# Another order of ScalarE's casts in the builds of right sides, and three row places with a prefetched first pair at two stage changes

**Trace summary.** The page is one execution under the profiler, slowest core; times in us unless marked ns, Lnnn a source line. Parts: engine busy times, 40 slices in busy tenths (PEclk is TensorE's granted clock), DMA queues, the critical chain, the costliest instruction groups (busy, mean ns, idle before and its releaser), DMA issues.

```text
span 6077.7 us, 79094 instructions; the slowest of 8 cores (6062.4 to 6077.7 us)
## 1 busy us (share of the span) xinstructions
PE 5599.9 (92%) x25176; PEld 2523.6 (42%) x25176; DVE 4039.3 (66%) x4815; ACT 2138.2 (35%) x3033; POOL 636.3 (10%) x796
## 2 busy tenths in 40 slices
PE   3899979999989869999999999999995999999992
PEld 1344434444434424444444444444442444444441
DVE  6777656665558866555555565555555888888865
ACT  3333343433232232222222223223223454444431
POOL 0000000110006510000000000000000122222111
PEclk8999989999999979999999999999997999999996
DMA  4323221122333352221212211222211466666666
GB/s 126 111 91 123 79 87 70 72 72 87 121 122 114 113 159 76 78 73 70 70 70 70 70 70 70 70 76 77 73 63 63 132 131 131 133 136 136 130 109 125
DMA packets 196215, 584.20 MB, mean 96 GB/s; under 512 B 23680, under 2 KB 23696, under 8 KB 195808
## 3 DMA queue, kind: packets, MB, share of 16 engines
q1 hardware_dynamic: 115200, 352.37, 17.4%
q0 software_dynamic: 76000, 209.99, 15.5%
q10 hardware_dynamic: 4608, 16.78, 0.8%
HBM read 428.06 MB, written 150.99 MB: 95 GB/s over the span
## 4 chain that ended last, share of the span: by engine, by line
PE 86%; DVE 6%; issue 4%; DMA 2%; ACT 1%; DVEq 0%; POOL 0%; SPq 0%; ACTq 0%; POOLq 0%
PE pa L472 8%; PE pa L474 8%; PE pa L476 8%; PE pc L472 8%; PE pc L476 8%; PE pc L474 8%; PE pb L472 8%; PE pb L474 8%; PE pb L476 8%; PE pd L476 4%; PE pd L474 4%; PE pd L472 4%; DVE bl L1165 2%; DVE tmp L1180 1%; ACT bh L780 1%
## 5 line engine op out<-in xcount | busy, mean ns | idle before, releaser
L897 DVE TENSOR_TENSOR rlo<-ssum,rhi 128x1024 bf16<-128x1024 f32 (+1 forms) x880 | 960.8, 1092 | 573.0 <-ACT rhi L554 572.7
L554 ACT CAST rhi<-ssum 128x1024 bf16<-128x1024 f32 (+1 forms) x880 | 786.3, 894 | 1370.4 <-PE pa L476 692.9
L883 DVE TENSOR_TENSOR ssum<-stg 128x1024 f32<-128x1024 f32 (+1 forms) x880 | 911.9, 1036 | 51.3 <-DVE rlo L897 37.4
L472 PE MATMUL pa<-bh,rhi 128*128 128x512 bf16 x2304 | 877.8, 381 | 34.4 <-DVE tmp L942 34.4
L472 PE MATMUL pb<-bh,rhi 128*128 128x512 bf16 x2304 | 874.8, 380 | 24.1 <-DVE bl L1165 24.1
L474 PE MATMUL pa<-bl,rhi 128*128 128x512 bf16 x2304 | 878.4, 381 | 0.0
L476 PE MATMUL pa<-bh,rlo 128*128 128x512 bf16 x2304 | 877.6, 381 | 0.0
L474 PE MATMUL pb<-bl,rhi 128*128 128x512 bf16 x2304 | 875.1, 380 | 0.0
L476 PE MATMUL pb<-bh,rlo 128*128 128x512 bf16 x2304 | 874.8, 380 | 0.0
L472 PE MATMUL pc<-bh,rhi 128*128 128x512 bf16 x2304 | 873.2, 379 | 0.9 <-DVE tmp L947 0.6
L476 PE MATMUL pc<-bh,rlo 128*128 128x512 bf16 x2304 | 873.2, 379 | 0.0
(11 more groups left out here) (248 smaller groups left out, 5687.2 us busy)
## 6 DMA issues: line engine op xcount, KB each, us to landing
stg<-w SPq DMA_DIRECT2D x256, 512.0 KB, 5.7
stg<-wif SPq DMA_DIRECT2D x128, 512.0 KB, 6.9
stg<-w2b SPq DMA_DIRECT2D x256, 256.0 KB, 5.4
fo_d<-tmp POOLq DMA_DIRECT2D x256, 256.0 KB, 4.4
z_d<-tmp POOLq DMA_DIRECT2D x128, 256.0 KB, 2.6
stg<-z_d POOLq DMA_DIRECT2D x64, 512.0 KB, 6.0
stg<-wgg SPq DMA_DIRECT2D x32, 512.0 KB, 5.4
stg<-woo SPq DMA_DIRECT2D x32, 512.0 KB, 6.0
```

The lines of the kernel that those rows point to most:

```text
L472: te.matmul(bk[p][:], ah, bcol(bh[p], col0 + k), start=st, stop=False, skip_group_check=cont)
L554: act.copy(out=rhi[q % RING][:, 0:n], in_=src).then_inc(S["hi"], 1)
L883: ve.tensor_tensor(ssum[m % 2][:, 0:n], quarter(s, k0), quarter(s, k1), op).then_inc(S["sum"], 1)
L897: ve.tensor_sub(rlo[q % RING][:, 0:n], src, rhi[q % RING][:, 0:n]).then_inc(S["lo"], 1)
```

**Old kernel.**

| what | value |
| --- | --- |
| time, median (lowest) | 6078.18 us (6074.67) |
| profiled execution, its span | 6079.3 us, 6077.7 us |
| TensorE matmul, VectorE, ScalarE busy | 92%, 66%, 35% |
| chain that ended last | TensorE 86%, VectorE 6%, issue 4%, DMA 2% |
| build C, 70 to 184 us | TensorE busy 57.8 of 114 us, granted clock 0.73 |
| build I, 774 to 846 us | TensorE busy 47.8 of 72 us, granted clock 0.77 |
| build O, 1738 to 1806 us | TensorE busy 47.5 of 68 us, granted clock 0.83 |
| build F, 2125 to 2240 us | TensorE busy 60.8 of 115 us, granted clock 0.72 |
| between the builds, e.g. 846 to 1426 us | TensorE busy 577 of 580 us, granted clock 1.00 |

**Task.**

```
x = x + LN(attn(LN(x)))          # x: 4 x 2048 tokens x 2048, f32
x = x + LN(ffn(LN(x)))
attn(h): i, f, g = h@Wi.T, h@Wf.T, h@Wg.T        # 2048 x 2048 each
         gate = sigmoid(f);  o = scan(a=gate, b=silu(i)*(1-gate))   # along tokens
         return (rmsnorm(o)*w * g*sigmoid(g)) @ Wo   # 2048 x 2048
ffn(h):  hid = silu(h@W1.T) * (h@W3.T)            # 8192 wide
         return fwht(hid) @ W2.T
```

**Modification.**

- In `sides` ScalarE casts the high parts 0 and 1 of a pair, then the low parts of the pair before from the two banks, then the high parts 2, 3, 4, and last the high parts 5 and 6 from the banks. All four builds of C, I, O and F take this order.
- Stages I and O use three places for row pairs in place of two (stage C keeps two, F had three). The first pair of I and of O goes to the third place, and its load is queued on SyncE before the waits for the end of the stage before. In I the third place is two tiles of `tmp` (`pair_at`).
- TensorE waits for the last read of its banks by the stage before (`eC22`) ahead of the first pair's sums, and ScalarE no longer waits for the stores `do1` and `do2` ahead of O's build; VectorE still does.

```diff
--- before.py
+++ after.py
@@ -217,10 +217,18 @@
 
         def ring_of(stage, j):
 
-            if stage == "F":
-                return j % 3, (12 if j % 3 < 2 else 0) + j // 3 + 1
-            m = PAIR0[stage] + j
-            return j % 2, m // 2 + 1
+            if stage == "C":
+                return j % 2, j // 2 + 1
+
+            r = j % 3 if stage == "F" else (j + 2) % 3
+            before = {"I": (4, 4, 0), "O": (7, 6, 3), "F": (10, 8, 6)}[stage]
+            return r, before[r] + j // 3 + 1
+
+        def pair_at(stage, j):
+            r, _ = ring_of(stage, j)
+            if stage == "I" and r == 2:
+                return T(11, 2), T(13, 2)
+            return lxa[r], lxb[r]
 
         def quarter(s, k):
             n = depth(s) * P
@@ -237,8 +245,6 @@
         B_SUM = (None, None, 0, 1, 2, 3, 4)
 
 
-
-        HI_ORDER = (0, 1, 5, 6, 2, 3, 4)
         B_PE = (5, 6)
 
         def lows(m):
@@ -289,26 +295,24 @@
                     n_xs[j % 8] += 1
                     sp.dma_start(out=X(j % 8), in_=rows(src, j)).then_inc(S[f"xs{j % 8}"], 16)
 
-            def pair_rows(src, stage):
-                for j in range(NPAIR):
+            def pair_rows(src, stage, first=0, last=NPAIR):
+                for j in range(first, last):
                     r, _ = ring_of(stage, j)
                     n = PAIR0[stage] + j
-                    if stage == "F":
-                        if j >= 3:
-
-                            sp.wait_ge(S["blo"], lows(n - 2))
-                            sp.wait_ge(S["bla"], 2 * (n - 2))
+                    turn = 2 if stage == "C" else 3
+                    if j >= turn:
+
+                        sp.wait_ge(S["blo"], lows(n - turn + 1))
+                        sp.wait_ge(S["bla"], 2 * (n - turn + 1))
+                        if stage == "F":
                             sp.wait_ge(S["dx2"], 32 * (j - 2))
-                    elif j >= 2:
-
-                        sp.wait_ge(S["blo"], lows(n - 1))
-                        sp.wait_ge(S["bla"], 2 * (n - 1))
                     if n_pair[r]:
                         sp.wait_ge(S[f"xa{r}"], 16 * n_pair[r])
                         sp.wait_ge(S[f"xb{r}"], 16 * n_pair[r])
                     n_pair[r] += 1
-                    sp.dma_start(out=lxa[r], in_=rows(src, j)).then_inc(S[f"xa{r}"], 16)
-                    sp.dma_start(out=lxb[r], in_=rows(src, j + 8)).then_inc(S[f"xb{r}"], 16)
+                    xa, xb = pair_at(stage, j)
+                    sp.dma_start(out=xa, in_=rows(src, j)).then_inc(S[f"xa{r}"], 16)
+                    sp.dma_start(out=xb, in_=rows(src, j + 8)).then_inc(S[f"xb{r}"], 16)
 
             weights(0)
             stat_rows(xc_fm, 0)
@@ -317,17 +321,22 @@
             pair_rows(xc_fm, "C")
             for s in range(2, FIRST["I"] + 2):
                 weights(s)
+            for r in range(3):
+                sp.wait_ge(S[f"dxn{r}"], 16 * len(range(r, NT, 3)))
+            pair_rows(xn_d, "I", 0, 1)
 
             sp.wait_ge(S["prod"], 7 * FIRST["I"])
             sp.wait_ge(S["cs"], NT)
-            for r in range(3):
-                sp.wait_ge(S[f"dxn{r}"], 16 * len(range(r, NT, 3)))
-            pair_rows(xn_d, "I")
+            pair_rows(xn_d, "I", 1)
             for s in range(FIRST["I"] + 2, FIRST["O"] + 2):
                 weights(s)
+            sp.wait_ge(S["fz_mm"], 4)
+            sp.wait_ge(S["do1"], 16)
+            sp.wait_ge(S["do2"], 16)
+            pair_rows(og_d, "O", 0, 1)
             sp.wait_ge(S["do1"], 16 * NPAIR)
             sp.wait_ge(S["do2"], 16 * NPAIR)
-            pair_rows(og_d, "O")
+            pair_rows(og_d, "O", 1)
             for s in range(FIRST["O"] + 2, FIRST["F"] + 2):
                 weights(s)
             for b in ("dE0", "dE1", "dF0", "dF1", "dTa", "dTb"):
@@ -411,7 +420,11 @@
                 else:
                     te.wait_ge(S[f"xa{r}"], 16 * loads)
                     te.wait_ge(S[f"xb{r}"], 16 * loads)
-                for t, x in enumerate((lxb[r], lxa[r])):
+                if j == 0 and FIRST[stage]:
+
+                    te.wait_ge(S["eC22"], FIRST[stage])
+                xa, xb = pair_at(stage, j)
+                for t, x in enumerate((xb, xa)):
                     bank = side_banks(stage)[t]
                     if m:
                         te.wait_ge(S["bla"], 2 * (m - 1) + t + 1)
@@ -422,7 +435,7 @@
 
                 m = PAIR0[stage] + j
                 for t, p in enumerate(B_PE):
-                    te.wait_ge(S["bhi"], 7 * m + HI_ORDER.index(p) + 1)
+                    te.wait_ge(S["bhi"], 7 * m + p + 1)
                     te.matmul(side_banks(stage)[t][:], c_neg[:], bcol(bh[p], j), start=False, stop=True,
                               skip_group_check=True).then_inc(S["bpl"], 1)
 
@@ -804,15 +817,19 @@
                     else:
                         act.wait_ge(S[f"xa{r}"], 16 * loads)
                         act.wait_ge(S[f"xb{r}"], 16 * loads)
-                    side_hi(m, lxa[r], lxb[r], j, 0)
-                    side_hi(m, lxa[r], lxb[r], j, 1)
+                    xa, xb = pair_at(stage, j)
+                    side_hi(m, xa, xb, j, 0)
+                    side_hi(m, xa, xb, j, 1)
+                    if j:
+                        bank_lo(stage, m - 1, j - 1, 5)
+                        bank_lo(stage, m - 1, j - 1, 6)
+                    side_hi(m, xa, xb, j, 2)
+                    side_hi(m, xa, xb, j, 3)
+                    side_hi(m, xa, xb, j, 4)
                     bank_hi(stage, m, j, 5)
                     bank_hi(stage, m, j, 6)
-                    side_hi(m, lxa[r], lxb[r], j, 2)
-                    bank_lo(stage, m, j, 5)
-                    side_hi(m, lxa[r], lxb[r], j, 3)
-                    bank_lo(stage, m, j, 6)
-                    side_hi(m, lxa[r], lxb[r], j, 4)
+                bank_lo(stage, PAIR0[stage] + NPAIR - 1, NPAIR - 1, 5)
+                bank_lo(stage, PAIR0[stage] + NPAIR - 1, NPAIR - 1, 6)
 
             act.wait_ge(S["consts"], 96)
             for q in range(LEAD):
@@ -834,8 +851,6 @@
                 act.wait_ge(S["d" + key], STORED_ALL[key])
             run("G")
             act.wait_ge(S["og4"], NPAIR)
-            act.wait_ge(S["do1"], 16 * NPAIR)
-            act.wait_ge(S["do2"], 16 * NPAIR)
             sides("O")
             run("O")
             root(small(4), 14)
@@ -1156,7 +1171,7 @@
 
             def side_low(m, xa, xb, j, p):
 
-                ve.wait_ge(S["bhi"], 7 * m + (HI_ORDER.index(p) if m < 32 else p) + 1)
+                ve.wait_ge(S["bhi"], 7 * m + p + 1)
                 if B_SUM[p] is None:
                     w, c = B_SIDE[p][0]
                     x = half(xa if w == "a" else xb, c)
@@ -1234,10 +1249,11 @@
                     else:
                         ve.wait_ge(S[f"xa{r}"], 16 * loads)
                         ve.wait_ge(S[f"xb{r}"], 16 * loads)
-                    side_sums(m, lxa[r], lxb[r], j)
+                    xa, xb = pair_at(stage, j)
+                    side_sums(m, xa, xb, j)
                     if stage in NORM0 and j + ahead < NPAIR:
                         norm_pair(stage, j + ahead)
-                    side_low(m, lxa[r], lxb[r], j, 4)
+                    side_low(m, xa, xb, j, 4)
 
             ve.wait_ge(S["consts"], 96)
             add_part(0)
```

**Predicted.** TensorE was taken to set the end almost everywhere, so only the four builds could give time back: I about 18 us, O about 13, C 3, F 0 to 1 lost, together 33 us, giving 6045 us, range 6032 to 6062 us.

**Outcome.** The edit saved 0.92% of the run time.

The kernel after takes 6021.3 us (median of three undisturbed executions, 6019.0 to 6021.5) against 6074.7 and 6078.2 us before: a ratio of 0.9908, 95% interval 0.9879 to 0.9937. The profiled execution has a span of 6017.5 us against 6077.7 us. The forecast was 6045 us, range 6032 to 6062: the way was right, the size was not. Some executions on these chips had one die several per cent slower at a lower granted clock, and in all experiments only cores 0 to 3 where they were undisturbed are compared, by the slowest of the four. By that measure the kernel after takes 6018.0 us (three executions) and the kernel before 6075.1 us (three executions, taken beside the experiments): 57 us. The kernel after was not run again beside the experiments.

The account below looks back on a forecast made before the run.

Parts of the forecast that it names:

- Stage C, counted as 3 us gained: Build C: VectorE no longer waits for TensorE's sums mid-pair, but the next load takes over; 3 us gained.
- Stage F, counted as 0 to 1 us lost: Build F: stays bound by its loads and stores, 0 to 1 us lost.
- Stage I, counted as 18 us gained: Build I: early pair 7 us and waits about 16 us gained, less 2 us cast order and 3 us slow start.
- the waits before pairs 2, 4 and 6: Build I: with three places these load waits go, with the low clock behind them; about 16 us gained.
- Stage O, counted as 13 us gained: Build O: 7 us gained at its head, 10 at the waits, less 4; about 13 us.
- The early first pair: Head of build I: pair 1's sums start near 785 instead of 791.8, 7 us gained; pair 1 starts slow, 3 us.
- The cast order's price: Build I: banks emptied after two more casts cost 0.3 us a pair, 2 us in all; period about 5.8 us.
- The lower clock after each load: Builds I and O: after a load two matmuls take 2.05 us, against 1.10 us when a pair follows without a gap.
- The way to the other side: All builds: gaps keep TensorE's clock low, 3.3 us more a pair, 20 a build; C's loads late; end 6088 us.

**Why the prediction was wrong, and where it was right.**

The kernel became 57 us faster, where 33 us had been counted. The main cause is two separate gains that hardly touch. ScalarE's new cast order takes 28.5 us of VectorE's waits out of build C; with it alone the kernel is 30 us faster: 22.9 in stage C and 7.3 from stage F to the end. The three row places and the early first pair take three of four loads off the chain of build I and shorten build O alike; with them alone it is 32 us faster: 16.8 in stage I and 14.2 in O. Together they give 57 us, 5 less than the sum, and most of the 5 is missing in I. (All times of stages are medians of cores 0 to 3, from one profiled execution of each kernel.)

- **Stage C, counted as 3 us gained: wrong, it is 21.8 us.** This is the step that failed, and it is 19 of the 24 us by which the whole was missed. The mechanism was named in the main: VectorE stood in the middle of each pair for ScalarE's casts, which stood behind TensorE's sums, and after the change a load takes over. But neither of its two sizes was read from rows. The wait that goes is 28.5 us over 14 waits. The load that takes over costs 10.1 us over 6 waits, as it lands in 3.5 to 4.9 us in this stage. The difference, 18.4 us, is nearly what the stretch between the first and the last norm lost (97.7 to 78.6 us). That the order does it, and not the loads of one execution, is shown by the order alone (670.6 us for stage C, against 693.5 before and 671.7 after) and by the old order in the kernel after (693.4 us).
- **The end of a build: given no term, it is 2 to 5 us in each of C, I and F.** With the old order the last low part of VectorE waited for ScalarE's last cast. At the end of build C TensorE stood idle 3.06 us, started the stage's steps at the full clock, and from 189.1 to 192.1 us ran at the lower one. With the new order it waited 0.98 us and stayed at the full clock. From the last pair's f32 sums to the end of stage C it takes 595.9 us on all of cores 0 to 3 in both kernels with the old order, and 590.3 to 593.4 us in all with the new. In stage I the same stretch is 594.1 us with the old order (on six of eight cores; 595.4 and 597.0 on two) and 592.0 us on all cores of the kernel after.

```profile
187.92 0.38 PE L472 MATMUL pb<-bh,rhi 128*128 128x512 bf16 x1 [3.06 <-DVE bl L1165]
```

```profile
168.46 0.38 PE L485 MATMUL pb<-bh,rhi 128*128 128x512 bf16 x1 [0.98 <-ACT bl L806]
```

- **Stage F, counted as 0 to 1 us lost: wrong in sign.** F to the end is 6.6 us shorter, 7.3 with the order alone and 1.0 with the places alone, so the order gives it. From the last f32 sums of build F to the end of the kernel it takes 3846.8 us before and 3842.2 us after (3842.3 with the order alone, 3846.4 with the places alone): some 4 to 5 us are the end of the build. The rest lies in the build, where loads and stores stay on the chain, and is no larger than the spread of the cores.
- **Stage I, counted as 18 us gained: 14.6 us, or 20.1 us between the slowest cores.** The steps hold: the waits before pairs 2, 4 and 6 went, and with them the lower clock behind them. From pair 1 to the last pair it took 48.3 us on core 3 of before and 38.6 us on core 1 of after; on cores 0 to 2 of before it took 45.2 us. The count was made on core 3, where the four loads on the chain took 23.0 us in all, against 19.2 to 19.5 us on cores 0 to 2, so part of its size belongs to that core alone.
- **Stage O, counted as 13 us gained: right, 14.4 us.**
- **The early first pair, counted in I as 7 us gained by pair 1's sums and 3 us lost as pair 1 starts slow: right.** Counted from the stage's last scan, pair 1's sums start after 17.7 us on core 3 of before and after 10.7 us on core 1 of after: 7.0 us sooner. They then run at the lower clock, and pair 2 follows after 8.6 us instead of 6.0: 2.6 us lost. So about 4 us are left, and without the early load the kernel was 7 us slower in all, 4.5 us in I and 3.9 in O.
- **The cast order's price, counted as 0.3 us a pair in I: right in sign, 0.5 us.** With the old order and three places a pair took 5.50 us, with the new one 6.02 us.
- **The lower clock after each load, read as 2.05 us for two matmuls: not every time.** In build O of before the sums behind one of the loads took 1.10 us after 2.55 us of idle, in build I one took 1.75 us after 2.66 us.
- **The way to the other side, the lower clock all through the builds: it did not come.** The granted clock of build I rose from 0.78 on core 3 (0.84 on core 1) to 0.91 on core 1.

```profile
775.50:846.50 71.00, 47.76 (x101) 18.56 (x101) 40.05 (x64) 37.49 (x72) 0.18 (x1) 0.78 0.35 119
```

```profile
754.30:810.00 55.70, 39.61 (x102) 15.52 (x103) 41.18 (x67) 38.76 (x72) 0.18 (x1) 0.91 0.39 132
```

Before and after, build I, in windows (stretch and length, busy us (instructions) of TensorE, its weight loads, VectorE, ScalarE, GpSimd, then granted clock, DMA share and GB/s): TensorE's busy time for the same matmuls is 8.2 us shorter, against core 1 of before (45.6 us) 6.0 us.

**What to carry to other kernels.**

In these traces ScalarE runs its casts in the order of its program, so a cast that needs nothing but VectorE, written behind a cast that waits for TensorE, makes VectorE wait for TensorE: add up such a wait over all its repeats in the list of waits before a gain is sized (here 28.5 us), and price what takes over by the same stage's own rows (here 10.1 us). The same list tells when to stop: putting the low casts off to the next pair, which looked like part of the cure, held the row place back, and an order with nothing put off was 16 us faster at once. And look at more than one core before a wait is sized: the slowest core of before spent 7 us more in stage I than three others, in later loads. The Trainium skill's page "Perfetto Trace Analysis" (Optimization Strategy) advises to take each regime of a kernel by itself and follow a gap to the instruction that ends it; here the four builds were such stretches, and build C, counted at 3 us, gave the most.

**What the runs showed of the hardware that was not expected.**

- The length of the idle time just before does not settle the clock. In build O of before two pairs came behind the same idle time, one at the 1.2 GHz level (2.05 us for two matmuls) and one at the 2.4 GHz level (1.10 us):

```profile
1759.40 2.05 PE L418 MATMUL pc<-tmp,c_id 128*128 128x512 f32 x2 [2.55 <-DMA tmp<-og_d]
...
1773.71 1.10 PE L418 MATMUL pc<-tmp,c_id 128*128 128x512 f32 x2 [2.55 <-DMA tmp<-og_d]
```

  In build C of after, sums that followed 3.38, 4.65, 4.83 and 5.12 us of idle ran at the lower level, those that followed 3.23 and 3.95 us began at the higher one. In build I of after six gaps of 1.15 us did not cost the clock. In build C of before every pair stood behind 6.7 to 7.0 us of idle and began at the lower level.
- An f32 matmul of the program takes about four times a bf16 matmul of the same shape: the starts of the f32 ones on the chain are 0.86 us apart, those of the bf16 ones 0.22 us, both at the full clock.

```profile
773.31 0.86 PE pc L432 x2
774.17 0.86 PE pd L431 x2
```

  The Trainium skill's page "FP8 and Floating Point Precision" (TensorE Precision Notes) says that true FP32 takes four passes through the array. By that rule, the trace agrees in the time: each of these rows is one matmul of the program (half of a sum), recorded as two instructions that take 0.86 us together.
- The same matmuls at the head of stage C, by the chain, before and after:

```profile
189.10 0.43 PE pa L474
189.53 0.43 PE pa L476
```

```profile
169.49 0.22 PE pa L487
169.70 0.22 PE pa L489
```

  The Trainium skill's page "TensorE: Matmul & The Clock Gate" (Wait — 56ns, not 53.3ns?) has 426.7 ns and 215.7 ns from start to start for 512 columns at the two levels; the trace agrees with 0.43 and 0.22 us.
